# A graph convolution's maximum and statistics read its PSUM bank instead of a copy in SBUF

### Which function is being tuned?

```python
scores = jnp.einsum('bihd,bjhd->bhij', qh, qh) / np.float32(np.sqrt(headdim))
attn = jax.nn.softmax(scores, axis=-1)
out = jnp.einsum('bhij,bjhd->bihd', attn, qh).reshape(B * N, k, total)
fused = out @ W_lin.T + b_lin
...
def _instance_norm(x, axes):
    mu = x.mean(axis=axes, keepdims=True)
    var = x.var(axis=axes, keepdims=True)
    return (x - mu) / jnp.sqrt(var + 1e-05)
...
h1 = jnp.einsum('oc,bnkc->bonk', W_conv1, g1)
h1 = _lrelu(_instance_norm(h1, (2, 3)))
feats1 = h1.max(axis=-1)
...
h2 = jnp.einsum('oc,bnkc->bonk', W_conv2, g2)
h2 = _lrelu(_instance_norm(h2, (2, 3)))
feats2 = h2.max(axis=-1)
```

### Which lines change?

The maximum and the statistics read `conv_ps` itself. ScalarE's move, the tile `h` and the semaphore `convolved_moved` are gone; TensorE writes the bank again once the statistics of the batch before have been made (`convolved_used`). The factor 64 stays in the values: the bias is multiplied by 64, and the norm's epsilon by 64 squared. The order of the instructions on each engine is otherwise as before.

```diff
--- before.py
+++ after.py
@@ -157,6 +157,7 @@
         iota = sb("iota", [P, N], F16)
         ones = sb("ones", [P, 1], BF16)
         eps = sb("eps", [P, 1], F32)
+        eps_scaled = sb("eps_scaled", [P, 1], F32)
 
         feats0 = sb("feats0", [C, B, N], F32)
         sorted_pts = sb("sorted_pts", [P, NB, PAIRS * P], F32)
@@ -218,7 +219,7 @@
                       ("d", (2, PAIRS, GROUPS * 32), F16), ("e", (2, TILES * HEADS, 32), F32),
                       ("u", (2, PAIRS, COLS), F32), ("dt", (3, TILES, PAIRS * P), F16),
                       ("et", (2, TILES * HEADS, 32), F32), ("a_hi", (2, TILES * HEADS, 32), F16),
-                      ("a_lo", (2, TILES * HEADS, 32), F16), ("h", (COLS,), F32)]
+                      ("a_lo", (2, TILES * HEADS, 32), F16)]
 
         plan_token = [("x1", (N,), F32), ("wide", (4 * N,), F32), ("sc", (4, 4, C), F32), ("xt", (KC, C), F32), ("x16", (KC, 2 * C), F16),
                       ("qkv", (QKV,), F32), ("qt", (KC, C), F32), ("kt", (KC, C), F32), ("ctx", (CHUNK,), F32),
@@ -310,7 +311,7 @@
         scores_masked, maxima_ready, maxima_taken_off, exponentials_ready = (sem(n) for n in ("scores_masked", "maxima_ready", "maxima_taken_off", "exponentials_ready"))
         sums_ready, reciprocals_ready, weights_ready, weights_turned_ready = (sem(n) for n in ("sums_ready", "reciprocals_ready", "weights_ready", "weights_turned_ready"))
         weights_high, weights_low = sem("weights_high"), sem("weights_low")
-        weighed, weighed_moved, convolved, convolved_moved, convolved_used = (sem(n) for n in ("weighed", "weighed_moved", "convolved", "convolved_moved", "convolved_used"))
+        weighed, weighed_moved, convolved, convolved_used = (sem(n) for n in ("weighed", "weighed_moved", "convolved", "convolved_used"))
 
         finish_link, channel_deviation, feats1_ready, feats2_ready = (sem(n) for n in ("finish_link", "channel_deviation", "feats1_ready", "feats2_ready"))
         third_convolved, third_deviation, third_variance = (sem(n) for n in ("third_convolved", "third_deviation", "third_variance"))
@@ -336,7 +337,7 @@
         LB = [(L, b) for L in range(2) for b in range(B)]
         feats_in = (feats0, feats1)
         feats_out = (feats1, feats2)
-        N_SET = 8
+        N_SET = 9
         JOBS = B * METHODS
 
 
@@ -483,7 +484,7 @@
         @block.gpsimd
         def _(pool):
 
-            to_set = ((ones[:], 1.0), (eps[:], EPS), (w_nb[:, 0], 0.0), (w_ce[:, 0], 0.0), (centre[:, N:], 0.0),
+            to_set = ((ones[:], 1.0), (eps[:], EPS), (eps_scaled[:], EPS * W_SCALE ** 2), (w_nb[:, 0], 0.0), (w_ce[:, 0], 0.0), (centre[:, N:], 0.0),
                       (followers[:], 0.0), (G["d"].rearrange("p a b c -> p (a b c)"), 0.0), (G["e"][:, :, :, ROWS:32], 0.0))
             assert N_SET == len(to_set)
             for area, value in to_set:
@@ -606,8 +607,8 @@
                 act.activation(w_rest[:, L, 0:M], ce, ACT.Copy, scale=W_SCALE)
                 act.activation(w_ce[0:C, L, 0:M], ce, ACT.Copy, scale=W_SCALE)
                 at += PAIRS * M
-            act.activation(bias[0:OUT_CH[0], 0:1], bank[5][0:OUT_CH[0], 0:1], ACT.Copy)
-            act.activation(bias[:, 1:2], bank[5][:, 1:2], ACT.Copy).then_inc(weights_moved, 1)
+            act.activation(bias[0:OUT_CH[0], 0:1], bank[5][0:OUT_CH[0], 0:1], ACT.Copy, scale=W_SCALE)
+            act.activation(bias[:, 1:2], bank[5][:, 1:2], ACT.Copy, scale=W_SCALE).then_inc(weights_moved, 1)
 
 
             def count_later(k):
@@ -752,7 +753,7 @@
 
                 def deviations(b):
                     act.wait_ge(finish_link, 6 * (B * L + b) + 1)
-                    act.activation(small[0:M, b:b + 1], mv[0:M, b, 1:2], ACT.Sqrt, bias=eps[0:M]).then_inc(channel_deviation, 1)
+                    act.activation(small[0:M, b:b + 1], mv[0:M, b, 1:2], ACT.Sqrt, bias=eps_scaled[0:M]).then_inc(channel_deviation, 1)
 
 
                 def u_out(t, par, q):
@@ -768,15 +769,6 @@
                             over(weighed_ps[rows, 0, c0:], [[512, STRIPS], [2 * ROWS, tiles(t)], [1, ROWS]]),
                             ACT.Copy)
                     ins.then_inc(weighed_moved, 1)
-
-
-                def conv_out(t):
-                    act.wait_ge(convolved, base + t + 1)
-                    if base + t >= 1:
-                        act.wait_ge(convolved_used, base + t)
-                    n = LAST if t == ALL_STEPS - 1 else BATCH
-                    act.activation(G["h"][0:M, 0:n * K], conv_ps[0:M, 0, 0:n * K], ACT.Copy,
-                                   scale=1.0 / W_SCALE).then_inc(convolved_moved, 1)
 
 
                 def step(t, par, b):
@@ -795,8 +787,6 @@
                         u_out(t - 2, t % 2, 0)
                     if 1 <= t < ALL_STEPS:
                         rounded(t - 1, (t - 1) % 2)
-                    if 3 <= t <= ALL_STEPS + 2:
-                        conv_out(t - 3)
                     if 2 <= t <= ALL_STEPS + 1:
                         u_out(t - 2, t % 2, 1)
                 steps(act, step)
@@ -1050,7 +1040,7 @@
 
                         pe.wait_ge(weighed_moved, PAIRS * (base + t) + 1)
                         if base + t >= 1:
-                            pe.wait_ge(convolved_moved, base + t)
+                            pe.wait_ge(convolved_used, base + t)
                         pe.matmul(to, w_nb[:, L, 0, :], G["u"][:, par, 0, 0:n * K], start=True, stop=False)
                         at = place(t, b)[1]
                         at = slice(at, at + n)
@@ -1108,7 +1098,7 @@
                 pe.wait_ge(centres_ready, B * (L + 1))
                 pe.wait_ge(centre_weights_ready, 1)
                 if L:
-                    pe.wait_ge(convolved_moved, ALL_STEPS)
+                    pe.wait_ge(convolved_used, ALL_STEPS)
                 dense(bank[2], WARM_UP_LAYER[L][0])
                 steps(pe, step)
                 if L == 0:
@@ -1572,15 +1562,15 @@
 
                 def maxima_out(t, b):
                     n = points(t)
-                    dve.wait_ge(convolved_moved, base + t + 1)
+                    dve.wait_ge(convolved, base + t + 1)
                     at = place(t, b)[1]
                     at = slice(at, at + n)
-                    dve.tensor_reduce(maxima[:, at], G["h"][0:M, 0:n * K].rearrange("p (n i) -> p n i", i=K), AX.X, ALU.max)
+                    dve.tensor_reduce(maxima[:, at], conv_ps[0:M, 0, 0:n * K].rearrange("p (n i) -> p n i", i=K), AX.X, ALU.max)
 
 
                 def statistics(t):
                     st = slice(6 * t, 6 * (t + 1))
-                    dve.bn_stats(stats[0:M, st], G["h"][0:M, 0:points(t) * K]).then_inc(convolved_used, 1)
+                    dve.bn_stats(stats[0:M, st], conv_ps[0:M, 0, 0:points(t) * K]).then_inc(convolved_used, 1)
 
                 def softmax(t):
```

### What did one profiled run look like?

How to read it: one execution, slowest core, us unless ns; L and a number is a source line. 1 busy time by engine, 2 the same in 40 slices (tenths; PEclk the granted TensorE clock), 3 DMA queues, 4 the chain that set the end, 5 groups by cost and what they waited for, 6 DMA issues and landing times.

```text
span 497.8 us, 18247 instructions; the slowest of 8 cores (489.8 to 497.8 us)
## 1 busy us (share of the span) xinstructions
PE 359.5 (72%) x8023; PEld 213.2 (43%) x8023; DVE 400.6 (80%) x895; ACT 304.5 (61%) x555; POOL 237.7 (48%) x201
## 2 busy tenths in 40 slices
PE   0310599878787776878996777787787777997996
PEld 0210567444343443433693434444444443344555
DVE  5898984899999999998406858899999993766674
ACT  2254443368788777778313468899998888213741
POOL 2091401367688555531004375689998864110410
PEclk9999979877788899789998757778877779999977
DMA  4200227100000000000229960000000000005020
GB/s 111 86 1 1 90 44 213 24 4 2 4 4 3 3 3 4 1 4 3 52 48 299 326 214 3 3 3 3 4 4 3 3 24 1 1 1 165 6 86 5
DMA packets 15439, 23.13 MB, mean 46 GB/s; under 512 B 4128, under 2 KB 7680, under 8 KB 15360
## 3 DMA queue, kind: packets, MB, share of 16 engines
q1 hardware_dynamic: 13552, 20.60, 14.2%
q10 hardware_dynamic: 1808, 1.36, 1.0%
HBM read 19.78 MB, written 0.08 MB: 40 GB/s over the span
## 4 chain that ended last, share of the span: by engine, by line
DVE 42%; PE 35%; issue 12%; ACT 8%; DMA 2%; POOL 1%; SPq 0%; ACTq 0%; DVEq 0%; POOLq 0%
DVE work L1616 8%; PE conv_ps L1054 5%; PE conv_ps L1061 5%; PE weighed_ps L973 5%; DVE work L1601 4%; DVE mx L1609 3%; ACT work L766 3%; PE weighed_ps L1038 2%; DVE work L1623 2%; PE turned_ps L1004 2%; DVE stats L1583 2%; DVE rs L1594 2%; PE scores_ps L1014 2%; PE conv_ps L962 2%; DVE w_qkv L1398 2%
## 5 line engine op out<-in xcount | busy, mean ns | idle before, releaser
L532 POOL TENSOR_TENSOR work<-work 128x480 f16<-128x480 f32 (+1 forms) x88 | 103.6, 1198 | 61.4 <-DVE work L1537 57.3
L1054 PE MATMUL conv_ps<-work,w_nb 128*128 128x480 f32 (+1 forms) x88 | 59.4, 764 | 62.7 <-ACT work L778 59.2
L766 ACT ACTIVATE work<-weighed_ps 64x480 f32<-64x480 f32 (+1 forms) x176 | 97.4, 553 | 2.9 <-PE weighed_ps L1038 1.4
L548 POOL TENSOR_TENSOR work<-work 128x512 f16<-128x512 f32 (+1 forms) x44 | 50.0, 1136 | 89.4 <-ACT work L730 89.4
L723 ACT ACTIVATE work<-work 128x480 f32<-128x480 f32 (+1 forms) x44 | 26.2, 596 | 55.6 <-DVE work L1616 55.6
L1616 DVE TENSOR_TENSOR work<-work,mx 128x480 f32<-128x480 f32 (+1 forms) x44 | 59.9, 1361 | 0.1
L1061 PE MATMUL conv_ps<-work,w_nb 128*128 128x480 f32 (+1 forms) x88 | 58.8, 757 | 0.0
L716 ACT ACTIVATE work<-turned_ps 128x1024 f16<-128x1024 f16 (+1 forms) x44 | 44.2, 1004 | 10.4 <-PE turned_ps L1004 9.5
L1601 DVE TENSOR_TENSOR work<-scores_ps,same_point 128x480 f32<-128x480 f32 (+1 forms) x44 | 28.0, 635 | 22.7 <-PE scores_ps L1014 22.7
L1612 DVE TENSOR_TENSOR work<-work,rr 128x480 f32<-128x480 f32 (+1 forms) x44 | 45.5, 1033 | 0.1
L1054 PEld LDWEIGHTS conv_ps<-work,w_nb 128*128 128x128 f32 x88 | 16.6, 232 | 67.3 <-issue 58.8
(11 more groups left out here) (277 smaller groups left out, 703.6 us busy)
## 6 DMA issues: line engine op xcount, KB each, us to landing
w_qkv<-w_q SPq DMA_DIRECT2D x2, 2048.0 KB, 19.1
marks_area<-w_o SPq DMA_DIRECT2D x2, 2048.0 KB, 24.4
work<-key_scratch SPq DMA_DIRECT2D x4, 512.0 KB, 4.8
work<-feats SPq DMA_DIRECT2D x32, 64.0 KB, 2.3
w_up_area<-w_a SPq DMA_DIRECT2D x1, 2048.0 KB, 9.2
w_qkv<-w_a SPq DMA_DIRECT2D x1, 2048.0 KB, 8.9
w_qkv<-w_k SPq DMA_DIRECT2D x1, 1024.0 KB, 6.3
w_qkv<-w_v SPq DMA_DIRECT2D x1, 1024.0 KB, 11.7
```

The costliest lines, as they stand in the source:

```text
L532: ins = pool.tensor_tensor(over(G["d"][:, slot, g, 32 * first:], [[32, n // GROUP], [K, GROUP], [1, K]]), over(G["sorted_t"][:, b, g, cols ...
L548: pool.tensor_tensor(G["a_lo"][:, 1 - par, blocks], G["et"][:, 1 - par, blocks], G["a_hi"][:, 1 - par, blocks], ALU.subtract).then_inc(wei ...
L766: ins = act.activation(over(G["u"][rows, par, q, :], [[ROWS, STRIPS], [ROWS * STRIPS, tiles(t)], [1, ROWS]]), over(weighed_ps[rows, 0, c0: ...
L1054: pe.matmul(to, w_nb[:, L, 0, :], G["u"][:, par, 0, 0:n * K], start=True, stop=False)
```

### How long did it take before?

| | before |
|---|---|
| time, median of 3 runs (lowest, highest) | 500.88 us (500.32, 501.49) |
| profiled execution: span of its slowest core, core 7 | 497.8 us |
| spans of the 8 cores | 489.8 to 497.8 us |
| busy: PE, DVE, ACT, POOL | 72%, 80%, 61%, 48% of the span |
| granted TensorE clock, die 0 and die 1 | 0.885 and 0.879 of full speed |
| chain that ended last: DVE, PE, issue, ACT | 42%, 35%, 12%, 8% |
| ScalarE's moves of `conv_ps` (L778) | 44, median 0.566 us |
| VectorE's statistics (L1583) | 44, median 0.639 us, starts from 115.6 to 425.4 us |

### Did it help?

New time over old: 1.348, so slower.

| | before | after |
|---|---|---|
| time, median of 4 runs (lowest, highest) | 501.19 us (500.32, 501.92) | 675.71 us (672.08, 677.77) |
| profiled execution: span of its slowest core | 497.8 us | 675.9 us (its time: 677.77 us) |
| granted TensorE clock, die 0 and die 1 | 0.885, 0.879 | 0.780, 0.789 |

The ratio of the times is 1.348, with a 95% interval of 1.342 to 1.354. The page of the changed kernel has these lines: busy time by engine, then two groups with the idle time just before them.

A forecast was written before the change was run, and what follows sets the result against it. VectorE sets the pace in the graph loops before; after the change VectorE and TensorE take turns, mostly at low TensorE clock. 500.9 + 170 (tied steps) + 8 (drains) - 14 (clock recovery) = 665 us, range 612 to 695 us.

The forecast's parts named there:

- The copy's time saves nothing: ScalarE's move of the convolution's output: lies beside VectorE's path in the graph loops, so the 0.57 us leaving ScalarE save nothing.
- The engines take turns: Graph loops: convolution t-3 waits for VectorE's statistics of t-4, and VectorE's next masking needs scores queued behind that convolution.
- The size of a step: Graph loops: 5.4 + 0.15 + 6.1 = 11.6 us a step at low clock, against 6.5 and 6.7 us before.
- The 5.4 us: VectorE's part of a step, masking to statistics, as entered in the 11.6 us step; [rows 1] gave 5.6 us.
- the forecast's figure for a full clock throughout: Whole kernel if TensorE kept full clock: about 610 us; a step would last 9.9 us.
- The clock: TensorE's part of most steps: low clock after idling over 5 us; 6.55 us read at half clock, 4.1 at full.
- The sum: Whole kernel: 500.9 + 170 + 8 - 14 = 665 us.
- The tied steps of the loops: Some 17 steps of each layer: 17 x (11.6 - 6.5) + 17 x (11.6 - 6.7) = 170 us added.
- The last steps of the loops: Drains, where convolution and statistics alternate without scores: may lose 4 us a layer, together 8 us.
- the discount of 14 us: TensorE's parts of the steps: about 14 us less where the clock recovers within a part.
- The 6.1 us for the part: TensorE's part of a step, first half of the convolution to end of scores, as entered in the 11.6 us step.

### Why was the prediction right?

The change made the kernel slower, 675.7 against 501.2 us, because TensorE may write the convolution's bank only after VectorE's statistics, and these stand at the end of VectorE's step, while VectorE's next step needs scores that TensorE makes behind that convolution. The kernel before with nothing changed but that wait, copy and all, took 676.9 us.

- **The copy's time saves nothing.** The prediction put ScalarE's 0.57 us a step off the path. That held for the order of the instructions as it is: with the copy kept and only the release made late, the time was the same within 0.2% (676.9 and 675.7 us). It does not hold for every order. With VectorE's maximum and statistics put ahead of its softmax the kernel takes 550.5 us with the copy and 491.9 us without it, as VectorE then waits 87.8 us in all for the copy.
- **The engines take turns.** It argued that the convolution waits for the statistics, that the next scores come behind the convolution in TensorE's order, and that VectorE's next masking needs the scores. The profile after shows both waits, 196.4 us of TensorE for the statistics and 197.4 us of VectorE for the scores. With the two calls moved ahead of the softmax, still reading PSUM and still releasing the bank, the step was 6.4 us instead of 11.5 us and the time 491.9 us.
- **The size of a step.** It put VectorE's part (masking to statistics) at 5.4 us, TensorE's (convolution to scores) at 6.1 us, the hand-overs at 0.15 us and the step at 11.6 us. Measured means were 5.24 us, 6.00 us, 0.24 us for the two hand-overs, and 11.34 and 11.68 us for the step in the two layers. The 5.4 us had no row behind it: the one part that was read had 5.6 us. With the 9.9 us a step that follow from 5.6 us, the forecast's figure for a full clock throughout is 621 us and not about 610 us. It had taken the steps before as 6.5 and 6.7 us; they were 6.53 and 6.54 us.
- **The clock.** It expected the low clock in most of TensorE's part, as TensorE would be idle for over 5 us ahead of it. In one such part the granted clock was 0.54, behind 5.66 us of idling, and the part took 6.6 us, where 4.1 us had been read at full clock before; over 34 parts the mean clock was 0.61. With 14 matmuls whose output nobody reads put into TensorE's idle stretch, the part ran at a granted clock of 1.00 and took 3.85 us on average, and the kernel took 633.8 us. The Trainium skill, page "TensorE: Matmul & The Clock Gate", section "What's actually happening", says that the throttled state is the default and that activity releases it; this run agrees. The clock is thus part of the loss and not all of it: 34 steps of 6.00 - 3.85 = 2.15 us are 73 us, as an estimate, of 174.5 us, and the rest is the two engines' parts lying behind each other even at full clock. The fillers gave back only 42 us. They often overran the statistics, which put the convolution 0.7 us later in each step, and VectorE's part became 0.3 us longer.
- **The sum.** The forecast was 665 us, and 675.7 us was measured. The tied steps of the loops were to cost 170 us, and the loops cost 171.0 us. That this agrees so closely is luck in part: the terms were 87 us for the first layer and 83 us for the second, where 81.6 and 89.4 us were measured, and the two errors cancel. The last steps of the loops, where convolution and statistics alternate without scores, were to cost 4 us a layer; the stretch behind the first loop's last masking grew by 5.9 us and that behind the second's by 0.7 us. All that lies outside the loops grew by 7.2 us, where 8 us had been put down. The term that was wrong was the discount of 14 us for a clock that recovers within a part. The 6.1 us for the part already stood below the 6.55 us that had been read behind an idle stretch, and 6.00 us was measured, so the recovery was counted twice; without the discount the sum is 679 us.
- **Reading PSUM is not a cost to speak of.** The maximum's median went from 602 ns (the first line, of the kernel before) to 612 ns, and the statistics' from 639 to 641 ns:

```profile
L1578 DVE TENSOR_REDUCE feats<-work x44: 304/602/653, 115.1 to 425.1; 64x48 f32<-64x480 f32 x21, 128x48 f32<-128x480 f32 x21, 64x16 f32<-64x160 f32 x1, 128x16 f32<-128x160 f32 x1
...
L1568 DVE TENSOR_REDUCE feats<-conv_ps x44: 317/612/658, 115.9 to 603.3; 64x48 f32<-64x480 f32 x21, 128x48 f32<-128x480 f32 x21, 64x16 f32<-64x160 f32 x1, 128x16 f32<-128x160 f32 x1
...
L1573 DVE BATCH_NORM_STATS2 stats<-conv_ps x44: 314/641/655, 116.4 to 603.5; 64x6 f32<-64x480 f32 x21, 128x6 f32<-128x480 f32 x21, 64x6 f32<-64x160 f32 x1, 128x6 f32<-128x160 f32 x1
```

Those lines give an operation's shortest, median and longest duration in ns. The Trainium skill, page "Perfetto Trace Analysis", section "Optimizing Scalar/DVE Operations", gives VectorE about 60 ns of access overhead per instruction on SBUF and about 125 ns on PSUM. The medians here moved by 10 and 2 ns, less than that difference of 65 ns, and the measurement decides. With both operations put ahead of the softmax the maximum's median was 641 ns from PSUM and 646 ns from the copy in SBUF, so its place in the step moved it more than the memory did.

### What carries over to other kernels?

A copy out of PSUM also decouples the engine that writes the bank from the one that reads it. Before it is removed, ask where the new releasing instruction stands in its engine's order, and what stands behind the wait on the engine that is released: if the releaser's next work comes from there, the two take turns, and their parts add up. The remedy here was to put the last read of the bank at the head of the reader's step; with it the same removal made the kernel 1.8% faster than before, and neither half of that pair was worth having alone (675.7 and 550.5 us).

### What did the runs show of the hardware?

VectorE's subtraction of the maxima on the same tile sizes takes 1.48 us while GpSimd works beside it and 0.65 us where GpSimd has ended. Two steps of the changed kernel:

```profile
192.39 2.42 POOL L533 TENSOR_TENSOR work<-work 128x480 f16<-128x480 f32 x2
...
193.85 1.48 DVE L1606 TENSOR_TENSOR work<-work,mx 128x480 f32<-128x480 f32 x1
194.78 1.57 POOL L511 TENSOR_TENSOR w_up_area<-w_up_area 128x512 bf16<-128x512 f32 x1
...
203.51 2.00 POOL L533 TENSOR_TENSOR work<-work 128x480 f16<-128x480 f32 x2
...
205.95 0.65 DVE L1606 TENSOR_TENSOR work<-work,mx 128x480 f32<-128x480 f32 x1
```

In the first step the earlier pair of GpSimd's operations is busy from 192.39 to 194.81 us and the subtraction begins at 193.85; in the second GpSimd ends at 205.51, ahead of it. The same holds for all 42 subtractions of this size on that core: the 33 that began while a GpSimd operation ran ended 0.51 to 0.52 us behind the end of that operation and took 1.19 to 1.61 us, and the 9 others took 0.65 us. The Trainium skill, page "SBUF — State Buffer", section "SBUF: two separate sides", says that the two engines share a port pair, and that where a VectorE operation has two SBUF inputs and a GpSimd operation reads SBUF, the one which comes second is blocked for the whole instruction of the other. The subtraction of the first step, which has two SBUF inputs, agrees: it began 0.96 us before GpSimd's end and ended 0.52 us behind it (195.33 against 194.81), nearly the 0.65 us that it takes alone. No run here moved GpSimd's work by itself, so this cause is read from the trace and not shown by an experiment. By this reading VectorE's part of a step, 4.2 to 6.0 us in the changed kernel, moved with GpSimd's timing although VectorE's own work was the same. Over 34 steps it was 5.24 us on average, with 27 subtractions begun beside GpSimd. With the extra matmuls in TensorE's idle stretch it was 5.56 us, with 33.
